# A five-stage network on one core: each stream's VectorE work in the delta loop cut into two alternating halves, its coefficient load issued ahead of the key rows, and the expert biases added by VectorE

### What does this kernel compute?

```python
# expert per batch: one of 16 experts and one gate for each of the 8 batches
scores = softmax(mean(x, axis=1) @ Wg + bg)
idx = argmax(scores); gate = scores[idx]
y = einsum('bsd,bdo->bso', x, We[idx]) + be[idx][:, None, :]
h = h + gate[:, :, None] * y
...
# delta rule: 8 heads of 16 features, 750 steps one after the other, S is 16 x 16 per head and batch
def step(S, inp):
    qt, kt, vt, bt = inp
    pred = einsum('bhk,bhkv->bhv', kt, S)
    S = S + einsum('bhk,bhv->bhkv', kt, bt * (vt - pred))
    return (S, einsum('bhk,bhkv->bhv', qt, S))
```

### What does the change do?

In the delta loop each of VectorE's six operations on a stream becomes two on two batches each, issued alternately, and each half waits for its own predecessor alone; the transposition becomes two of 64 columns (128 of the four batches' 192 are turned instead of 160). TensorE waits for each half's transposition separately. SyncE issues the load of coefficients before the key rows of the same chunk. In the expert per batch TensorE forms the eight batches' bias rows once, on 125 partitions, ScalarE scales them by the gates into a `bias` tile, and VectorE adds that tile to `h` before the expert's product arrives; the 48 bias products in the loop are gone.

```diff
 (expert per batch, TensorE)
+                pe.wait_ge(picked, 32 * B)
+                for part in range(2):
+                    mm = nc.tensor.matmul(psum[6 + part][0:TT, 0:D * B // 2], ones[0:1, 0:TT],
+                                          b_sel[:, part * B // 2:(part + 1) * B // 2, :].rearrange("p b d -> p (b d)"),
+                                          start=True, stop=True)
+                mm.then_inc(bias_psum, 1)
                 pe.wait_ge(gated_ready, 1)
...
-                            nc.tensor.matmul(out, ones[0:1, 0:TT], b_sel[:, bass.ds(2 * i + u, 1), :], start=True, stop=False)
                             mm = nc.tensor.matmul(out, xT[:, u, t * TT:(t + 1) * TT], w_sel[:, bass.ds(2 * i + u, 1), :],
-                                                  start=False, stop=True)
+                                                  start=True, stop=True)
 (ScalarE, ahead of the copies of xT)
+                act.wait_ge(gates_kept, 1)
+                act.wait_ge(bias_psum, 1)
+                for b in range(B):
+                    part, at = divmod(b, B // 2)
+                    ins = nc.scalar.activation(bias[0:TT, b, :], psum[6 + part][0:TT, at * D:(at + 1) * D], ACT.Identity,
+                                               scale=gates[0:TT, b:b + 1])
+                ins.then_inc(bias_ready, 1)
 (VectorE)
-                chain.link(nc.vector.tensor_tensor(b_sel[:], b_sel[:], spread(gates[0:1, :], D), ALU.mult))
+                dve.wait_ge(bias_ready, 1)
...
+                        rows = h[0:TT, bass.ds((2 * i + u) * NT, NT), :]
+                        chain.link(nc.vector.tensor_tensor(rows, rows, bias[0:TT, bass.ds(2 * i + u, 1), :].broadcast_to(
+                            [TT, NT, D]), ALU.add))
                         dve.wait_ge(y_psum, 2 * i + (u + 1))
 (delta loop, SyncE)
+                    if u == 0:
+                        sp.wait_ge(coef_free, turn + 1)
+                        sp.dma_start(coef[:, half]...).then_inc(coef_ready[half], 16)
                     if not isinstance(c, int):
                         sp.wait_ge(s_psum[1], 2 * (c - RING) + 2)
                     (the eight loads of key rows)
-                    if u == 0:
-                        (the same wait and load of coefficients)
 (TensorE, the updates)
-                    pass_gate(pe, u_ready[x], c + 1, gate)
                     for part in range(BS // 2):
+                        pass_gate(pe, u_ready[x], 2 * c + part + 1, gate)
 (VectorE; half(part, k) is operation k on two of the stream's four batches)
+                        for part in range(2):
+                            half(part, 0).then_inc(first_made[x], 1)
+                        for part in range(2):
+                            dve.wait_ge(first_made[x], 2 * c + part + 1)
+                            half(part, 1).then_inc(solved[part], 1)
+                        for k in range(2, SOLVE + 1):
+                            for part in range(2):
+                                if k == 3 and part == 0:
+                                    dve.wait_ge(rest_kept[x], c + 1 + 2)
+                                dve.wait_ge(solved[part], SOLVE * (STREAMS * c + x) + k - 1)
+                                half(part, k).then_inc(solved[part], 1)
+                        for part in range(2):
+                            dve.wait_ge(solved[part], SOLVE * (STREAMS * c + x) + SOLVE)
+                            half(part, SOLVE + 1).then_inc(u_ready[x], 1)
```

More of the change, by code:

```diff
@@ L798, in expert_of_batch @@
         b_sel = m.sbuf("b_sel", [1, B, D])
+        bias = m.sbuf("bias", [128, B, D])
         xT = m.sbuf("xT", [128, 2, L])
@@ L805, in expert_of_batch @@
             m.sem(s) for s in ("gates_ready", "gated_ready", "xT_ready", "xT_free", "y_psum", "y_free"))
+        bias_psum, bias_ready, gates_kept = (m.sem(s) for s in ("bias_psum", "bias_ready", "gates_kept"))
         per_part = [NEXP * SLOTS * ROW // 128 // ZERO_PARTS, B * L * ACTIVE * D // 128 // ZERO_PARTS]
@@ L920, in _ @@
                 chain.link(nc.vector.tensor_copy(gates[:], psum[5][:, 0:B]))
+                dve.sem_inc(gates_kept, 1)
                 dve.wait_ge(picked, 32 * B)
-                chain.add(nc.vector.tensor_tensor(w_sel[:], w_sel[:], spread(gates[:], D), ALU.mult))
-                chain.link(nc.vector.tensor_tensor(b_sel[:], b_sel[:], spread(gates[0:1, :], D), ALU.mult))
+                chain.link(nc.vector.tensor_tensor(w_sel[:], w_sel[:], spread(gates[:], D), ALU.mult))
                 dve.sem_inc(gated_ready, 1)
                 dve.sem_inc(y_free, 2)
+                dve.wait_ge(bias_ready, 1)
                 after = NTILES + chain.n
                 with dve.Fori(0, B // 2) as i:
-                    chain = Chain(dve, dve_chain, after + 2 * (2 + NT) * i)
+                    chain = Chain(dve, dve_chain, after + 2 * (3 + NT) * i)
                     for u in range(2):
+                        rows = h[0:TT, bass.ds((2 * i + u) * NT, NT), :]
+                        chain.link(nc.vector.tensor_tensor(rows, rows, bias[0:TT, bass.ds(2 * i + u, 1), :].broadcast_to(
+                            [TT, NT, D]), ALU.add))
                         dve.wait_ge(y_psum, 2 * i + (u + 1))
@@ L941, in _ @@
                         chain.settle()
-                    assert chain.n == 2 * (2 + NT)
+                    assert chain.n == 2 * (3 + NT)
 C = 10
@@ L1334, in delta_rule @@
         u_pad = m.sbuf("u_pad", [128, RING, B, 48])
-        u_rows = m.sbuf("u_rows", [128, RING, STREAMS, BS // 2, 96])
+        u_rows = m.sbuf("u_rows", [128, RING, STREAMS, BS // 2, 64])
         loaded, gate, pool_gate, zeroed = m.sem("loaded"), m.sem("gate"), m.sem("pool_gate"), m.sem("zeroed")
@@ L1350, in delta_rule @@
         dve_chain = m.sem("dve_chain")
+        solved = [m.sem(f"solved{part}") for part in range(2)]
         SOLVE = 5
@@ L1377, in body @@
                 def body(c, u, first, turn, half, uses, bank, tile):
+                    if u == 0:
+                        sp.wait_ge(coef_free, turn + 1)
+                        sp.dma_start(coef[:, half].rearrange("p b c k -> p b (c k)"),
+                                     coef_dram[:, :, bass.ds(c, RING), :].rearrange("b p c k -> p b (c k)")
+                                     ).then_inc(coef_ready[half], 16)
                     if not isinstance(c, int):
@@ L1402, in keep_u @@
                 def keep_u(c, u):
-                    pool.wait_ge(u_ready[0], c + 1)
-                    pass_gate(pool, u_ready[1], c + 1, pool_gate)
+                    pool.wait_ge(u_ready[0], 2 * c + 2)
+                    pass_gate(pool, u_ready[1], 2 * c + 2, pool_gate)
                     nc.gpsimd.tensor_copy(u_all[:, :, bass.ds(c * C, C)], u_pad[:, u, :, 0:C]).then_inc(u_kept, 1)
@@ L1469, in keep_rest @@
                 def keep_rest(c, x, bank):
-                    pass_gate(act, first_made[x], c + 1, act_gate)
+                    pass_gate(act, first_made[x], 2 * c + 2, act_gate)
                     nc.scalar.activation(
@@ L1510, in _, with body @@
                 dve.sem_inc(coef_free, 2)
-                def body(c, u, first, turn, half, uses, bank, tile):
-                    chain = Chain(dve, dve_chain, STREAMS * SOLVE * c + 1)
+                def body(c, u, first, turn, k_half, uses, bank, tile):
                     for x in range(STREAMS):
@@ L1517, in body @@
                             if u == 0:
-                                dve.wait_ge(coef_ready[half], 16 * uses)
+                                dve.wait_ge(coef_ready[k_half], 16 * uses)
                         dve.wait_ge(r_psum[x], c + 1)
[L1520 to L1539, removed]
+                        def half(part, k):
+                            lo = x * BS + part * BS // 2
+                            mine, b = slice(part * BS // 2, (part + 1) * BS // 2), slice(lo, lo + BS // 2)
+                            p_x, w_x, terms = prod[:, x, mine], coupled[:, x, mine], coupling[:, x, mine]
+                            inv1, cross, inv2 = (coef[:, k_half, b, u, n * SUB * SUB:(n + 1) * SUB * SUB].rearrange(
+                                "p b (t s) -> p b t s", s=SUB) for n in range(3))
+                            def along(values):
+                                return values.unsqueeze(2).broadcast_to([128, BS // 2, SUB, SUB])
+                            if k == 0:
+                                r_1 = psum[2 * x + bank][:, C * lo:C * (lo + BS // 2)].rearrange(
+                                    "p (b t) -> p b t", t=C)[:, :, 0:SUB]
+                                return nc.vector.tensor_tensor(p_x, inv1, along(r_1), ALU.mult)
+                            if k == 1:
+                                return nc.vector.tensor_reduce(u_pad[:, u, b, 0:SUB], p_x, AX.X, ALU.add)
+                            if k == 2:
+                                return nc.vector.tensor_tensor(terms[:, :, :, 0:SUB], cross, along(u_pad[:, u, b, 0:SUB]), ALU.mult)
```

(7 more changed lines are left out.)

### What does the profiler show before the change?

One profiled execution on the slowest core, in us unless ns is written; L12 is line 12 of the kernel. 1 busy time (PEld: TensorE's weight loads), 2 busy tenths in 40 slices (PEclk: granted clock), 3 DMA queues, 4 the chain that ended last, 5 costly groups with the idle time before them and its releaser, 6 DMA issues. The chain is left out here.

```text
span 2026.3 us, 56172 instructions
## 1 busy us (share of the span) xinstructions
PE 1458.4 (72%) x18052; PEld 993.6 (49%) x18052; DVE 997.4 (49%) x3215; ACT 943.0 (47%) x2415; POOL 423.6 (21%) x575
## 2 busy tenths in 40 slices
PE   8654599999999377765546778777767761499991
PEld 4333233333443245543324666666555551499991
DVE  1388122222222423666976777878456663133333
ACT  1143488888887200345322444444332220377770
POOL 0033000000000100004541111111114546255551
PEclk9766699999999555897775555555566555699995
DMA  3012423232320600112442223232101111766656
GB/s 72 4 68 91 82 39 46 46 46 46 46 43 2 264 25 7 28 33 100 170 185 65 78 67 82 63 82 63 26 7 29 32 25 36 247 212 206 207 153 190
DMA packets 152214, 167.82 MB, mean 83 GB/s; under 512 B 47855, under 2 KB 128957, under 8 KB 150206
## 3 DMA queue, kind: packets, MB, share of 16 engines
q1 hardware_dynamic: 132390, 133.98, 24.7%
q0 software_dynamic: 13504, 26.54, 4.1%
q10 hardware_dynamic: 6232, 6.14, 1.1%
HBM read 101.67 MB, written 66.53 MB: 83 GB/s over the span
## 5 line engine op out<-in xcount | busy, mean ns | idle before, releaser
L668 ACT ACTIVATE att_e<-tower_banks,att_guard 125x750 f32<-125x750 f32 x384 | 339.2, 885 | 75.8 <-PE tower_banks L565 71.6
L565 PE MATMUL tower_banks<-att_piece_b,att_piece_a 96*125 96x375 bf16 x768 | 202.5, 351 | 26.7 <-DMA att_piece_b<-head_pieces 10.2
L590 PE MATMUL tower_banks<-att_e,att_values 125*32 125x187 f32 (+2 forms) x2816 | 198.1, 355 | 14.9 <-DVEq L733 14.7
L2101 POOL DMA_INDIRECT result_rows<-experts_y,experts_index x128 | 127.8, 999 | 133.0 <-DVE experts_y L2224 110.7
L1638 POOL DMA_INDIRECT slot_rows<-finish_rows,finish_slot_in x96 | 114.5, 1193 | 166.0 <-ACT finish_rows L1852 106.2
L565 PEld LDWEIGHTS tower_banks<-att_piece_b,att_piece_a 96*125 96x125 bf16 x768 | 81.8, 139 | 130.3 <-ACT att_e L668 99.8
L729 DVE COPY att_values<-attention_values_n 125x64 f32 (+1 forms) x96 | 18.7, 195 | 243.8 <-ACT att_e L668 220.1
L1205 POOL TENSOR_TENSOR coef_products<-delta_values_k_all 128x675 f32 (+8 forms) x72 | 77.9, 1098 | 287.8 <-PEq L1213 226.0
L1447 PE MATMUL tower_banks<-delta_u_rows,delta_k_rows 26*32 26x64 f32 x2400 | 98.2, 307 | 55.3 <-issue 27.4
L1472 ACT ACTIVATE delta_coupling<-tower_banks 128x20 f32<-128x20 f32 x150 | 30.9, 206 | 217.7 <-DVE delta_prod L1530 217.7
L1436 PE MATMUL tower_banks<-delta_kv,delta_state 32*32 32x10 f32 x4800 | 106.6, 205 | 32.0 <-ACT delta_state L1482 24.8
(11 more groups left out here) (258 smaller groups left out, 2718.9 us busy)
## 6 DMA issues: line engine op xcount, KB each, us to landing
routing_w<-moe_w SPq DMA_DIRECT2D x128, 256.0 KB
chunk_coefficients<-coef_out SPq DMA_DIRECT2D x8, 2812.5 KB, 8.3
delta_coef<-chunk_coefficients SPq DMA_DIRECT2D x25, 900.0 KB, 5.2
delta_k_rows<-key_rows SPq DMA_DIRECT2D x600, 5.0 KB
head_pieces<-heads_pieces SPq DMA_DIRECT2D x8, 1125.0 KB, 5.2
att_piece_a<-head_pieces SPq DMA_DIRECT2D x96, 93.8 KB
att_piece_b<-head_pieces SPq DMA_DIRECT2D x96, 93.8 KB
slot_rows<-expert_of_batch_zeros POOLq DMA_DIRECT2D x6, 1290.0 KB, 12.2
```

The lines of the kernel that those rows point to most:

```text
L565: mm = nc.tensor.matmul(psum[2 * (q % 2) + half][0:TT, 0:HALF], piece_a[:, g, q, j * TT:(j + 1) * TT], piece_b[:, g, q, half * HALF:(half ...
L590: mm = nc.tensor.matmul(psum[4 + half][32 * q:32 * q + 32, lo:hi], values[0:TT, s % EBUFS, q, :, :].rearrange("p a f -> p (a f)"), e[0:TT, ...
L668: nc.scalar.activation(e[0:TT, s % EBUFS, q, :].rearrange("p (a t) -> p a t", a=2), psum_banks[0:TT, 2 * (q % 2):2 * (q % 2) + 2, 0:HALF], ...
L2101: nc.gpsimd.indirect_dma_start(pairs_dram, bass.IndirectOffsetOnAxis(index[0:HP, u, k:k + 1], 0), y[0:HP, u, k, :], None, bounds_check=B * ...
```

### What were the times without the change?

| what | value |
| --- | --- |
| time, median of 3 runs | 2024.82 us (2024.17 to 2027.22) |
| the profiled execution: its time, its span | 2028.11 us, 2026.3 us |
| delta loop, first and last start of VectorE's first operation (L1530) | 1072.8 and 1433.5 us |
| the stretch 1072 to 1436 us: busy PE, DVE, ACT | 279.75, 281.99, 154.02 us |
| granted TensorE clock in that stretch (share of full speed) | 0.50 |
| successive starts of L1530, streams in turn | 1230.13, 1232.30, 1234.44 us |
| expert loop: starts of VectorE's additions (L934) of successive batches | 732.99, 741.59, 750.19 us |
| the stretch 723 to 795 us: busy PE, DVE | 68.86, 18.25 us |
| first and last of L934 in that loop | 732.99 and 793.19 us |

### Faster or slower?

Faster: a run takes 3.9% less time than it did.

The changed kernel takes 1946.37 us in the median of 4 runs (1942.95 to 1954.97) against 2025.84 us before; the ratio is 0.9614, with a 95% interval of 0.9582 to 0.9647. The profiled executions span 1945.3 and 2026.3 us, 81.0 us apart.

| stretch | before | after | difference |
| --- | --- | --- | --- |
| start to the scaling of the chosen experts' weights | 720.48 | 722.18 | +1.7 |
| from there to the following LayerNorm (expert loop) | 76.35 | 42.10 | -34.25 |
| to the clearing of the key rows (projections, coefficients; not changed) | 267.13 | 262.49 | -4.6 |
| to VectorE's first operation of the delta loop | 8.89 | 5.54 | -3.35 |
| first to last of these operations (delta loop) | 360.7 | 318.9 | -41.8 |

A forecast was written before the change was run, and what follows sets the result against it. The prediction took all three changed stretches to lie on the path, with SyncE's issuing limiting the halves: 2025 - 30 - 33 - 17 = 1945 us, range 1922 to 1972 in 8 of 10 cases; slower 0.04.

The forecast's parts named there:

- Expert loop: Expert loop: without bias passes a batch takes about 4.3 us instead of 8.6; seven periods, 30 us less.
- TensorE would go on setting the pace at 4.3 us a batch: Expert loop: half of TensorE's twelve pass pairs go, leaving about 4.3 us; VectorE's work of about 3.9 us fits.
- Coefficients ahead of the key rows: Delta loop: coefficients come about 3.5 us earlier; of VectorE's 37.4 us wait all but some 4 goes, 33 us less.
- Halves: Delta loop: a two-half step takes about 0.25 us, not 0.29; stream pair 4.31 to about 4.0; 23 us, counted as 17.
- SyncE's issuing as the new limit: Delta loop: SyncE's issuing alone comes near 4.1 us per chunk, so 17 us is counted instead of 23.
- The way to end slower: Delta loop: waits let a half start only every 0.22 us instead of 0.12, adding 135 us; about 2090 us.

### Why the predicted time was met, and which of its terms were not

The main cause of the 80 us (2025.84 to 1946.37): the expert loop lost TensorE as its pacemaker, which took 34.25 us off (76.35 to 42.10 from the scaling of the weights to the next LayerNorm, in two traces), and the delta loop lost its waits for late coefficients and a tenth of VectorE's chain (from the first operation of a stream to the end of its transposition 2.13 us before and 1.89 after, in the median), which together took 45 us off (41.8 in the loop, 3.35 at its start).

- **Expert loop, forecast 30 us less, measured 34.25.** The direction was right. The step that failed was that TensorE would go on setting the pace at 4.3 us a batch, half of the old 8.6. VectorE sets it, at 4.08: its bias addition of 0.96, two additions in 1.02, statistics in 1.36 and the gaps between them. Seven periods give 7 x (8.60 - 4.08) = 31.6, and the first addition came 2.6 us earlier (9.9 us after the scaling of the weights instead of 12.5), not at about the same time. TensorE's granted clock was 0.50, its 1.2 GHz level, through the old loop, where it was busy 68.86 of 72 us and a pass came every 0.36 us. In the new one it averaged 0.70, with idle times between the batches. A batch's twelve passes took 1.57 us where the clock was 1.00, and 2.92 us, a pass every 0.21 us or so, where it was 0.50 (742.5 to 749.4 us). Both are shorter than VectorE's 4.08, so the clock sets nothing there. So without the bias products a pass became cheaper even at the same clock, and half of the old 8.6 us was too dear a price for TensorE's part. Why the old passes were dearer, no run shows.

```profile
742.54 2.92 PE L870 MATMUL tower_banks<-expert_of_batch_w_sel,expert_of_batch_xT 128*125 x12 [2.50 <-ACT expert_of_batch_xT L902]
```

- **Coefficients ahead of the key rows, forecast 33 us less, measured less.** This step was mis-sized: it took VectorE's idle time of 37.4 us, less the start, for the gain. The waits did vanish. In the whole change with VectorE's operations left whole, one wait of 3.8 us was left, the first. But against the kernel with the expert part alone on the same chip, where the waits were 31.6 us, the loop became only 14.7 us shorter (351.2 to 336.5) and its start 3.3: 18.0 us for 27.8 us of waits. The waits had covered other delays. One shows in the rows: VectorE stands for 0.42 us once in every six chunks, where its own hardware loop begins a new round, ten times after the first four turns of three chunks: the branch that closes the round ends 0.51 us before the next operation starts. And the first four turns gained nothing; they took 61 us with late coefficients and with early ones. In the first profiles the loop of before was 9.5 us slower, with coefficients that landed after 5.2 us rather than 4.9; there 41.8 + 3.35 - 15.9 = 29 us is left for this part with its start, a difference across runs and thus less sure. After the first four turns those two loops of before differ by 0.27 us a turn (14.24 and 13.97 from VectorE's starts), about as their landings do, and by 4 us in the first four. That the landing makes the 0.27 us is likely and not shown, as no run varied it by itself.
- **Halves, forecast 23 us less and 17 with SyncE as the limit; measured 15.9 on one chip.** This held in size and in mechanism. A step of two halves takes 0.25 us instead of 0.29. A pair of streams takes 3.99 us (first operations at 1182.45 and 1186.44 us) instead of 4.31. The way back over TensorE and ScalarE, from the end of a stream's transposition to its next first operation, shortened a little, from 2.10 to 1.98 us (1184.46 to 1186.44). It is now what sets the pair: at every second start VectorE waits 0.16 or 0.24 us for TensorE, and two chains of 1.89 us alone would take 3.78. With the coefficients late the halves were worth only 11.1 us, so the two parts of the delta loop help each other.
- **SyncE's issuing as the new limit, forecast at 4.1 us per chunk and 6 us in all.** It is 12.55 us per turn of three chunks, 4.18 per chunk. With only four of each chunk's eight key loads issued, all late coefficients but the first were gone, and the loop fell from 318.9 to 310.9 us. Of these 8.0 us, 4.2 came after the first four turns and are the price of this limit; the other 3.8 came in the first four, where no coefficients were late after the first, and their cause is open. SyncE starts with a lead that it loses slowly: without late coefficients the loop takes 12.2 us a turn, and from about its middle on the coefficients come late again, by 0.3 to 1.0 us.
- **The way to end slower did not come.** It supposed that waits between the halves let one start only every 0.22 us; they start every 0.12. (Its own figures, 2025 - 30 - 33 + 135, give 2097 us and not 2090.)

So the time was met in part by luck, as terms missed in both directions: the experts gave 4 us more than forecast (34.25 for 30), the delta loop with its start 5 us less (45.15 for 50), and the unchanged stretches of the two profiles were a net 1.6 us shorter (+1.7, -4.6, +1.3).

On two independent halves the Trainium skill's page "VectorE: DVE Perf Modes", section "The DRAIN you can't avoid", says that a next operation waits for the pipe to empty, and adds that one that is not held starts earlier. The trace bears out the addition: two operations of 0.20 us each took 0.32 together.

On the issuing, the page "DMA: Bandwidth & Descriptors" of the Trainium skill, section "Issuing engines are not separate DMA queues", says that the sequencer's time to start a transfer is usually small beside the transfer itself. For the coefficients the trace agrees, 0.40 us of issue with 5.2 us to landing. For the key rows it is the sum of the starts that counts: 24 of 0.47 us fill 11.3 of a turn's 12.55 us, however long one load takes.

### What carries over to other kernels?

An idle time that ends with a transfer is an upper bound of what an earlier transfer brings: here 27.8 us of waiting went and 18.0 us of time, since the waits had covered other delays, such as the pause of 0.42 us at each round of VectorE's loop. The engine that a row names for a wait is worth a second look when it had finished well before. Short dependent operations on VectorE, here of 100 columns and 0.26 us each, gained from being cut into two independent halves that are issued alternately, as long as what they return to was not the limit. When a loop gets faster, add up what each issuing queue does per round; SyncE's queue had waited for 42.7 of the 330 us looked at, 13%, and was the limit when the loop had become 12% shorter.

### What did the runs show that I had not expected?

The same key load costs SyncE more in the program's loop than ahead of it: the first 24, with fixed addresses, were issued in 9.54 us (0.40 each), the later ones, with addresses from the loop's counter and a wait ahead of each chunk's eight, in 11.3 to 11.5 us (0.47). Which of the two sets the price was not tried. And the loop starts slowly in both kernels: in the changed one three of the first four turns of SyncE's queue took about 16 us each (1037.53 to 1085.13 us) before the 12.5 us of the rest, with waits of VectorE for TensorE of up to 3.6 us. What delays TensorE there was not tried. In 1025 to 1100 us its products of the state pause four times, 8.8 us in all, without a wait that the profile shows, and with half the key loads three times, 4.8 us.
